# Where the candidate's input products stand in TensorE's order, in the last steps of a two-layer recurrent kernel

## The chip, the cores and the metric

The kernel runs on all eight cores of one Trainium2 chip. It has a batch of two sequences; core 0 and core 4 each compute one whole sequence, and the other six cores run the same program on zeros. The metric is the device time of the slowest core in microseconds (us).

## What is computed

Two recurrent layers over a sequence of T = 2048 steps with 512 channels, each added to its own input:

```python
x = x + _L0_cond_ref(x, cond_1024, L0_cond_Wx, L0_cond_Wh, L0_cond_b)     # LSTM
x = x + _L1_cond_ref(x, cond_1024, L1_cond_Wz, L1_cond_bz, ...)           # GRU

# LSTM, one step
a = xw_t + prev_h @ Wh          # xw_t = x_t @ Wx + b; a holds the gates i, f, o, g
i, f, o, g = sigmoid(a[:, :H]), sigmoid(a[:, H:2*H]), sigmoid(a[:, 2*H:3*H]), tanh(a[:, 3*H:])
next_c = f * prev_c + i * g
next_h = o * tanh(next_c)

# GRU, one step; every fourth step is propagated
z = sigmoid(concat(x_t, h) @ Wz + bz)
r = sigmoid(concat(x_t, h) @ Wr + br)
h_cand = tanh(concat(x_t, r * h) @ Wh + bh)
h_new = (1 - z) * h + z * h_cand
h_next = where(prop, tanh(h_new @ Wp + bp), h_new)
```

## The kernel before, in words

The sequence of 2048 steps is cut into 32 segments of 64, and the 32 segments are computed side by side as columns. Each segment begins some steps before its own start, so that its state has converged when its own steps begin: 40 such steps for the LSTM, 24 for the GRU. The LSTM therefore makes 104 steps and the GRU 88. The GRU's step g stands in the program's step i = g + 18, so the program makes 106 steps, i = 0 to 105. A flag at the end decides whether a general version of the kernel has to follow; in the runs shown it doesn't.

Weights and states are each held as a high and a low f16 half. One product of a 512x512 weight with a state is `fast_product` (L395): 32 matmuls of 128x128 weights with 64 columns (both halves of the state), two for every pair of tiles, all into one PSUM bank. Each matmul has a weight load of its own. The LSTM's four gates have the banks 0 to 3, in the order I, G, F, O; the GRU's R, Z, C (the candidate) and P (the propagation) have the banks 4 to 7.

A product is followed by the same short pipeline whatever the gate: VectorE adds up the partial sums in the bank (a TENSOR_REDUCE, L956, into `pre` for the LSTM and `g_pre` for the GRU), ScalarE takes tanh (L587, into `gates` or `g_gates`), and VectorE makes the new state from the gates. In the rows, `x_parts` is the state of either layer's input (the trace leaves the 1 of `x1_parts` out), `h_parts` that of the LSTM, `g_parts` that of the GRU, `rh_parts` the GRU's r*h, `prop_parts` the propagated state.

Each engine has its order of work written out by hand, as a loop over i (TensorE L461, ScalarE L631, GpSimd L778, VectorE L1127), and semaphores tie them together. `state_first(i)` (L231) is true from i = 83 on, where the order is another one. The LSTM's input products of steps 84 to 103 are not made again: they were kept in the DRAM tensor `kept_store` at earlier steps, SyncE brings them back three at a time, and ScalarE copies them into the PSUM banks (`put_back`, L607, L612) near the end of the step before. What TensorE does in such a step is:

- the LSTM's recurrent products for I and G (`lstm_h_products`, L416), 64 matmuls; they wait for `h_ready`, the LSTM state that VectorE made last, and for ScalarE's copies (`x_kept`)
- after a GRU step with (g mod 4) = 3, the propagation (`gru_p`, L451), 32 matmuls, which wait for the GRU's state (`g_ready`)
- the recurrent products for F and O, 64 matmuls
- the GRU's recurrent products for R and Z (`gru_rz`), 64 matmuls, which wait for the GRU's state
- the GRU's input products for R and Z of the next step (`gru_x_products`, L428), 64 matmuls
- the candidate's recurrent product (`gru_c`, L447), 32 matmuls, which waits for `rh_ready`
- the candidate's input product of the next step (`gru_x_products` again), 32 matmuls. It begins a new sum in bank 6, in which the product just named stands, so it waits for `c_sum`: VectorE must have added up that bank.

VectorE's order in such a step is: the sums of I and G (`lstm_sum`, L967), the sum of P if there is one, u, the sum of F, the propagated state if there is one (L1089 to L1098), the sum of O, v, the cell (L992), the sum of R, the scaled O gate (L996), the sum of Z, r*h in three instructions (L1040, L1040, L1048), the LSTM's state in three (L1021 to L1024), zc (L1052), the sum of C, and then, when ScalarE's tanh of the candidate has come, `gru_state` (L1054): fresh (L1059), the state and its halves (L1068, L1069, L1071). GpSimd makes `keep`, the LSTM's output and its halves (L748, L728, L730; `split_x1`, L750, waits for `x1_mm`, which the candidate's input product of two steps before sets), and the output (L771, L775). Steps 104 and 105 have no LSTM.

Of the kernel before, what the change touches and what calls it, by code (L numbers as in the profile page):

```python
# [32 lines left out]
R_, Z_, C_, P_ = range(4)  # L33
# [4 lines left out]
def lstm_h(g): return 4 + LSTM_ORDER.index(g)  # L38
def gru_x(g): return 8 + g
# [17 lines left out]
def segments_kernel(nc, x, h0, weights, biases, x1_store, kept_store, out):  # L57
# [18 lines left out]
    with ExitStack() as ctx:  # L76
# [125 lines left out]
        def gru_bank(g):  # L202
            return 4 + g

        def lstm_rough(i):

            return i < LSTM_ROUGH

        def gru_rough(g):
            return g < GRU_ROUGH  # L210

        def lstm_keeps(i):

            return LSTM_ROUGH <= i < LSTM_WARM

        def lstm_kept(i):

            return FIRST_KEPT <= i < LSTM_STEPS

        def gru_prop(g):  # L220
            return g % CHUNK == CHUNK - 1

        def gru_at(i):

            g = i - GRU_LATE
            return [g] if 0 <= g < GRU_STEPS else []

        def lstm_at(i):
            return [i] if i < LSTM_STEPS else []

        def state_first(i):  # L231

            return i + 1 >= FIRST_KEPT

        def propagated_at(i):

            return [g for g in gru_at(i - 1) if gru_prop(g) and state_first(i - 1)]
# [127 lines left out]
        def _(pe):  # L365
            mm = nc.tensor.matmul

            def max_spread(n):

                pe.wait_ge(spread_made, n + 1)  # L370
                mm(ps[:, MAX_BANK, 0:P], spread[:], identity[:], start=True, stop=True).then_inc(max_mm, 1)  # L371
# [23 lines left out]
            def fast_product(b, piece, state, first, last, rough):  # L395
                parts = 1 if rough else 2
                for m in range(N):
                    for n in range(N):
                        for w in range(parts):
                            ins = mm(slots(b)[:, 1:1 + parts, m, :], part(piece, w)[:, n * D + m * P:n * D + (m + 1) * P],  # L400
                                     state[:, n, 0:parts, :], start=first and m == n == w == 0,
                                     stop=last and m == n == N - 1 and w == parts - 1)
                return ins

            def lstm_x_products(i):
                pe.wait_ge(x_ready, i + 1)
                for k, g in enumerate(LSTM_ORDER):
                    if i == 0:
                        pe.wait_ge(low_made, lstm_x(g) + 1)
                    else:  # L410
                        pe.wait_ge(gate_sum, 4 * (i - 1) + k + 1)
                    if lstm_keeps(i - 1):
                        pe.wait_ge(x_taken, 4 * (i - 1 - LSTM_ROUGH) + k + 1)
                    fast_product(g, lstm_x(g), x_parts[:, i % 2], True, lstm_keeps(i), lstm_rough(i)).then_inc(x_mm, 1)

            def lstm_h_products(i, gates=range(4)):  # L416
                pe.wait_ge(h_ready, i + 1)
                for k in gates:
                    g = LSTM_ORDER[k]
                    if i == 0:  # L420
                        pe.wait_ge(low_made, lstm_h(g) + 1)
                    if lstm_keeps(i):
                        pe.wait_ge(x_summed, 4 * (i - LSTM_ROUGH) + k + 1)
                    if lstm_kept(i):
                        pe.wait_ge(x_kept, 4 * (i - FIRST_KEPT) + k + 1)
                    fast_product(g, lstm_h(g), h_parts, lstm_keeps(i) or lstm_kept(i), True, lstm_rough(i)).then_inc(gate_mm, 1)

            def gru_x_products(g, gates=(R_, Z_, C_)):  # L428
                pe.wait_ge(x1_ready, g + 1)
                for gate in gates:  # L430
                    if g:
                        pe.wait_ge((r_sum, z_sum, c_sum)[gate], g)
                    ins = fast_product(gru_bank(gate), gru_x(gate), x1_parts[:, g % 2], True, False, gru_rough(g))
                if C_ in gates:
                    ins.then_inc(x1_mm, 1)

            def gru_rz(g):
                if g % CHUNK == 0:
                    pe.wait_ge(prop_ready, g // CHUNK + 1)
                    state = prop_parts  # L440
                else:
                    pe.wait_ge(g_ready, g)
                    state = g_parts
                fast_product(gru_bank(R_), gru_h(R_), state, False, True, gru_rough(g)).then_inc(r_mm, 1)
                fast_product(gru_bank(Z_), gru_h(Z_), state, False, True, gru_rough(g)).then_inc(z_mm, 1)

            def gru_c(g):  # L447
                pe.wait_ge(rh_ready, g + 1)
                fast_product(gru_bank(C_), gru_h(C_), rh_parts, False, True, gru_rough(g)).then_inc(c_mm, 1)

            def gru_p(g):  # L451
                pe.wait_ge(g_ready, g + 1)
                if g >= CHUNK:
                    pe.wait_ge(p_sum, g // CHUNK)
                fast_product(gru_bank(P_), gru_h(P_), g_parts, True, True, gru_rough(g)).then_inc(p_mm, 1)
# [5 lines left out]
            for i in range(STEPS + 1):  # L461
                if state_first(i):
                    for _ in lstm_at(i):
                        lstm_h_products(i, (0, 1))
                    for g in propagated_at(i):
                        gru_p(g)
                    for _ in lstm_at(i):
                        lstm_h_products(i, (2, 3))
                    for g in gru_at(i):
                        gru_rz(g)  # L470
                    for g in gru_at(i + 1):
                        gru_x_products(g, (R_, Z_))
                    for g in gru_at(i):
                        gru_c(g)
                    for g in gru_at(i + 1):
                        gru_x_products(g, (C_,))
                    continue
                for g in gru_at(i):
                    gru_rz(g)
                for _ in lstm_at(i):  # L480
                    lstm_h_products(i)
                for g in gru_at(i):
                    gru_c(g)
                if i + 1 < FIRST_KEPT:
                    lstm_x_products(i + 1)
                for g in gru_at(i):
                    if gru_prop(g):
                        gru_p(g)
                if i == SCALE_STEP:
                    max_spread(2)  # L490
                if i + 1 == GRU_LATE:
                    pe.wait_ge(low_made, PIECES)
                    pe.wait_ge(gru_ready, 1)
                for g in gru_at(i + 1):
                    gru_x_products(g)
# [947 lines left out]
```

## Time and profile before

| what | value |
|---|---|
| median of 3 runs | 1258.97 us |
| lowest and highest run | 1258.17 and 1259.28 us |
| the profiled execution's own time | 1270.1 us |
| its span on the slowest core (core 4) | 1268.3 us |
| spans of the eight cores | 1259.1 to 1268.3 us |
| TensorE busy, share of the span | 88% |
| VectorE busy | 69% |
| ScalarE busy | 31% |
| GpSimd busy | 21% |

A profile is one execution; times in it are microseconds from the start of the span. TensorE has two lines of its own there, PE for matmuls and PEld for weight loads, which overlap. DVE is VectorE, ACT ScalarE, POOL GpSimd, SP SyncE. In a row of the timeline, the time in brackets is how long the engine sat idle ahead of the instruction, with the instruction that ended the wait. A matmul group's duration runs to the end of its last matmul, which overlaps the first of the next group, so that the pace of TensorE is read from one start to the next.

### The profile page before, as it was taken

How to read it: one execution, taken by the hardware profiler on the slowest of the kernel's cores; microseconds unless marked ns; L12 is line 12 of the kernel's file. 1: busy time of each engine (PE TensorE's matmuls, PEld its weight loads, DVE VectorE, ACT ScalarE, POOL GpSimd, SP SyncE). 2: the span in 40 equal slices, each digit the busy share in tenths (PEclk: the TensorE clock that was granted, in tenths of full speed). 3: DMA queues.
4: the chain of work that ended last, by engine and by line, in shares of the span. 5: the costliest groups of instructions: out<-in, count | busy, mean ns of one | idle time of the engine just before them, and what ended most of it. 6: DMA issues, size and time to landing. Idle time of an engine off the chain costs nothing.

```text
span 1268.3 us, 81157 instructions; the slowest of 8 cores (1259.1 to 1268.3 us)
## 1 busy us (share of the span) xinstructions
PE 1119.3 (88%) x37908; PEld 1107.0 (87%) x37908; DVE 873.7 (69%) x2307; ACT 395.4 (31%) x1070; POOL 266.8 (21%) x623
## 2 busy tenths in 40 slices
PE   0056579999999999999999999999999999999995
PEld 0056579999999999999999999999999999989994
DVE  4998778877777665565665665665655667777775
ACT  0243543333332222232222222322322233334331
POOL 0000011112111113223222222232232222222221
PEclk9985579999999999999999999999999999999998
DMA  9900000000000100000000000000000001111100
GB/s 288 335 9 3 3 4 21 29 29 30 21 29 22 45 5 4 13 5 13 13 5 13 5 13 13 5 13 5 13 13 5 13 21 37 37 37 29 37 12 13
DMA packets 11000, 39.89 MB, mean 31 GB/s; under 512 B 1440, under 2 KB 1440, under 8 KB 8608
## 3 DMA queue, kind: packets, MB, share of 16 engines
q1 hardware_dynamic: 10656, 34.63, 8.3%
q8 instruction: 298, 4.88, 1.7%
q14 instruction: 46, 0.38, 0.1%
HBM read 25.18 MB, written 9.44 MB: 27 GB/s over the span
## 4 chain that ended last, share of the span: by engine, by line
PE 81%; DVE 12%; ACT 3%; issue 2%; DMA 1%; SPq 0%; DVEq 0%
PE ps L400 81%; DVE arena L930 3%; DVE piece_max L880 3%; DVE pre L956 1%; DMA xs<-in_x 1%; ACT arena L583 1%; DVE g_pre L956 1%; ACT gates L587 1%; DVE largest L903 1%; DVE cell L992 0%; DVE xs L910 0%; ACT tanh_c L587 0%; DVE ps L956 0%; DVE v_ L987 0%; DVE h_parts L1006 0%
## 5 line engine op out<-in xcount | busy, mean ns | idle before, releaser
L400 PE MATMUL ps<-x_parts,arena 128*128 128x64 f16 (+1 forms) x17344 | 529.9, 192 | 55.3 <-DVE pre L956 23.5
L400 PEld LDWEIGHTS ps<-x_parts,arena 128*128 128x128 f16 x17344 | 513.8, 98 | 61.7 <-issue 40.0
L400 PE MATMUL ps<-h_parts,arena 128*128 128x64 f16 (+1 forms) x12032 | 369.1, 192 | 21.0 <-DVE h_parts L1006 9.5
L400 PEld LDWEIGHTS ps<-h_parts,arena 128*128 128x128 f16 x12032 | 357.5, 99 | 24.0 <-DVE h_parts L1006 11.0
L956 DVE TENSOR_REDUCE g_pre<-ps 128x128 f32<-128x384 f32 (+1 forms) x286 | 153.4, 537 | 233.0 <-PE ps L400 231.3
L956 DVE TENSOR_REDUCE pre<-ps 128x128 f32<-128x384 f32 (+1 forms) x416 | 217.0, 528 | 62.9 <-PE ps L400 60.5
L587 ACT ACTIVATE g_gates<-g_pre,back_half 128x128 f32<-128x128 f32 x176 | 70.6, 402 | 419.1 <-DVE g_pre L956 419.1
L587 ACT ACTIVATE gates<-pre,back_half 128x128 f32<-128x128 f32 x312 | 125.4, 402 | 225.9 <-DVE pre L956 225.8
L400 PE MATMUL ps<-g_parts,arena 128*128 128x64 f16 (+1 forms) x4592 | 148.8, 192 | 5.6 <-DVE g_parts L1071 3.6
L400 PEld LDWEIGHTS ps<-g_parts,arena 128*128 128x128 f16 x4592 | 139.8, 98 | 6.7 <-DVE g_parts L1071 4.0
L766 POOL TENSOR_TENSOR keep<-za,h 128x128 f32<-128x128 f32 x66 | 31.1, 472 | 320.7 <-ACT za L626 320.7
L400 PE MATMUL ps<-rh_parts,arena 128*128 128x64 f16 (+1 forms) x2624 | 90.3, 192 | 1.5 <-DVE rh_parts L1048 1.4
L400 PEld LDWEIGHTS ps<-rh_parts,arena 128*128 128x128 f16 x2624 | 82.0, 98 | 1.7 <-DVE rh_parts L1048 1.5
L587 ACT ACTIVATE g_gates<-g_pre,back 128x128 f32<-128x128 f32 x110 | 44.2, 402 | 116.0 <-DVE g_pre L956 115.9
L748 POOL TENSOR_TENSOR xs<-h_lstm,xs 128x128 f32<-128x128 f32 x64 | 34.7, 542 | 182.1 <-DVE h_parts L1022 182.1
L730 POOL TENSOR_TENSOR x_parts<-xs,x_parts 128x128 f16<-128x128 f32 x128 | 54.7, 428 | 10.5
L587 ACT ACTIVATE gates<-pre,back 128x128 f32<-128x128 f32 x104 | 41.8, 402 | 36.4 <-DVE pre L956 36.3
L1059 DVE TENSOR_TENSOR fresh<-zc,g_gates 128x128 f32<-128x128 f32 x88 | 42.0, 477 | 12.9 <-ACT g_gates L587 12.8
L371 PE MATMUL ps<-identity,spread 128*128 128x128 bf16 x3 | 0.8, 281 | 53.3 <-DVE spread L872 53.3
L371 PEld LDWEIGHTS ps<-identity,spread 128*128 128x128 bf16 x3 | 0.3, 104 | 53.5 <-issue 28.0
L583 ACT ACTIVATE arena<-arena,weight_scale 128x2048 f16<-128x2048 f32 x15 | 29.8, 1994 | 53.6 <-DVE back_half L893 51.6
L400 PE MATMUL ps<-prop_parts,arena 128*128 128x64 f16 (+1 forms) x1312 | 42.0, 192 | 3.3 <-DVE prop_parts L1096 1.5
(102 smaller groups left out, 839.2 us busy)
## 6 DMA issues: line engine op xcount, KB each, us to landing
arena<-in_weights SPq DMA_DIRECT2D x15, 1024.0 KB, 34.2
kept_store<-kept SPq DMA_DIRECT2D x20, 256.0 KB, 2.4
kept<-kept_store SPq DMA_DIRECT2D x20, 256.0 KB, 2.7
xs<-in_x SPq DMA_DIRECT2D x1, 4096.0 KB, 16.5
out<-y SPq DMA_DIRECT2D x16, 256.0 KB, 2.0
h_raw<-in_h SPq DMA_DIRECT2D x1, 2.0 KB, 1.7
bias_raw<-in_biases SPq DMA_DIRECT2D x1, 16.0 KB, 3.2
```

Of the source, the lines that this page charges most:

```text
L371: mm(ps[:, MAX_BANK, 0:P], spread[:], identity[:], start=True, stop=True).then_inc(max_mm, 1)
L400: ins = mm(slots(b)[:, 1:1 + parts, m, :], part(piece, w)[:, n * D + m * P:n * D + (m + 1) * P], state[:, n, 0:parts, :], start=first and ...
L583: nc.scalar.activation(part(i, 0), arena[:, i + SHIFT, :], ACT.Identity, scale=scale_of(i)).then_inc(high_made, 1)
L587: return nc.scalar.activation(dst, src, ACT.Tanh, scale=scale)
L730: g.tensor_tensor(lo, src, hi, ALU.subtract).then_inc(ready, 1)
L748: g.tensor_tensor(x1_of(n), h_lstm[:, i % 2], xs[:, (i - LSTM_WARM) % L], ALU.add).then_inc(x1_made, 1)
L766: g.tensor_tensor(keep[:], za[:], state_before(n), ALU.mult).then_inc(keep_made, 1)
L880: return v.tensor_reduce(out=piece_max[:, i:i + 1], in_=arena[:, i + SHIFT, :], axis=AX.X, op=ALU.max, apply_absolute_value=True)
L903: chain(v.tensor_reduce(out=largest[:, 0:1], in_=flat, axis=AX.X, op=ALU.max, apply_absolute_value=True))
L930: v.scalar_tensor_tensor(out=part(i, 1), in0=arena[:, i + SHIFT, :], scalar=scale_of(i), in1=part(i, 0), op0=ALU.mult, op1=ALU.subtract).t ...
L956: v.tensor_reduce(out=dst, in_=three.rearrange("p k m s -> p m s k"), axis=AX.X, op=ALU.add).then_inc(done, by)
L1059: v.tensor_tensor(fresh[:], zc[:], g_gates[:, C_], ALU.mult).then_inc(fresh_made, 1)
```

## The change

In the steps in which `state_first` holds, the candidate's input product is no longer issued at the end of the step before it is needed, but in the step itself, behind the LSTM's products for I and G. No other engine's code is changed.

```diff
                 if state_first(i):
                     for _ in lstm_at(i):
                         lstm_h_products(i, (0, 1))
+                    if state_first(i - 1):
+                        for g in gru_at(i):
+                            gru_x_products(g, (C_,))
                     for g in propagated_at(i):
                         gru_p(g)
                     for _ in lstm_at(i):
...
                         gru_x_products(g, (R_, Z_))
                     for g in gru_at(i):
                         gru_c(g)
-                    for g in gru_at(i + 1):
-                        gru_x_products(g, (C_,))
                     continue
```

On TensorE, two steps without a propagation, before. `x1_parts` is the GRU's input; x32 behind `rh_parts` is the candidate's input product, x64 behind `g_parts` is that of R and Z:

```order
L400 MATMUL ps<-h_parts,arena 128x2x32 x128
L400 MATMUL ps<-g_parts,arena 128x2x32 x64
L400 MATMUL ps<-x1_parts,arena 128x2x32 x64
L400 MATMUL ps<-rh_parts,arena 128x2x32 x32
L400 MATMUL ps<-x1_parts,arena 128x2x32 x32
L400 MATMUL ps<-h_parts,arena 128x2x32 x128
```

And the same place in the changed kernel:

```order
L400 MATMUL ps<-g_parts,arena 128x2x32 x64
L400 MATMUL ps<-x1_parts,arena 128x2x32 x64
L400 MATMUL ps<-rh_parts,arena 128x2x32 x32
L400 MATMUL ps<-h_parts,arena 128x2x32 x64
L400 MATMUL ps<-x1_parts,arena 128x2x32 x32
L400 MATMUL ps<-h_parts,arena 128x2x32 x64
```

Between the product with `rh_parts` and the candidate's input product now stand 64 matmuls of the LSTM, I and G; F and O follow behind it.

On TensorE, the head of a step with a propagation, in the changed kernel (before, its first three rows were `rh_parts` x32, `x1_parts` x32, `h_parts` x64):

```order
L400 MATMUL ps<-rh_parts,arena 128x2x32 x32
L400 MATMUL ps<-h_parts,arena 128x2x32 x64
L400 MATMUL ps<-x1_parts,arena 128x2x32 x32
L400 MATMUL ps<-g_parts,arena 128x2x32 x32
L400 MATMUL ps<-h_parts,arena 128x2x32 x64
L400 MATMUL ps<-prop_parts,arena 128x2x32 x64
```

Here the propagation (`g_parts` x32) has the same 96 matmuls between itself and the product with `rh_parts` as before. Twenty-two products change their place in the code. Those of steps 84 to 103 change their place in TensorE's order. In steps 104 and 105 there are no LSTM products, and TensorE's order is what it was.

## Rows read from the trace of the kernel before

**Rows 1.** The page's head and busy time of each engine, core 4.
```profile
span 1268.3 us, 81157 instructions; the slowest of 8 cores (1259.1 to 1268.3 us)
...
PE 1119.3 (88%) x37908; PEld 1107.0 (87%) x37908; DVE 873.7 (69%) x2307; ACT 395.4 (31%) x1070; POOL 266.8 (21%) x623
```

**Rows 2.** TensorE in two stretches: busy us, count, granted clock, DMA share, GB/s.
```profile
450.00:1010.00 560.00, 558.41 (x19043) 1.00 0.03 9
1027.00:1241.00 214.00, 196.58 (x6566) 1.00 0.11 31
```

**Rows 3.** Waits of TensorE from 950 us to the end: total, times, longest.
```profile
PE ps L400 <- DVE g_pre L956: 16.3, 22, 0.7
...
PE ps L400 <- DVE prop_parts L1096: 1.5, 5, 0.3
```

**Rows 4.** Timeline of TensorE, steps 85 and 86 (start, us, engine, instruction, count).
```profile
1038.16 1.09 PE L400 MATMUL ps<-x_parts,arena 128*128 128x64 f16 x32 [0.74 <-DVE g_pre L956]
1039.09 3.90 PE L400 MATMUL ps<-h_parts,arena 128*128 128x64 f16 x128
1042.83 2.03 PE L400 MATMUL ps<-g_parts,arena 128*128 128x64 f16 x64
1044.72 2.03 PE L400 MATMUL ps<-x_parts,arena 128*128 128x64 f16 x64
1046.59 1.10 PE L400 MATMUL ps<-rh_parts,arena 128*128 128x64 f16 x32
1048.43 1.09 PE L400 MATMUL ps<-x_parts,arena 128*128 128x64 f16 x32 [0.74 <-DVE g_pre L956]
...
1051.22 1.10 PE L400 MATMUL ps<-g_parts,arena 128*128 128x64 f16 x32
1052.16 2.03 PE L400 MATMUL ps<-h_parts,arena 128*128 128x64 f16 x64
1054.49 2.04 PE L400 MATMUL ps<-prop_parts,arena 128*128 128x64 f16 x64 [0.30 <-DVE prop_parts L1096]
```

**Rows 5.** Timeline of VectorE, from the candidate's sum to the next one.
```profile
1037.46 0.56 DVE L956 TENSOR_REDUCE g_pre<-ps 128x128 f32<-128x384 f32 x1 [0.27 <-PE ps L400]
...
1039.51 0.29 DVE L1071 TENSOR_TENSOR g_parts<-h,g_parts 128x128 f16<-128x128 f32 x1
...
1040.23 0.56 DVE L956 TENSOR_REDUCE pre<-ps 128x128 f32<-128x384 f32 x1 [0.43 <-PE ps L400]
...
1041.16 0.56 DVE L956 TENSOR_REDUCE pre<-ps 128x128 f32<-128x384 f32 x1 [0.38 <-PE ps L400]
...
1042.19 0.29 DVE L981 SCALAR_TENSOR_TENSOR u<-gates 128x128 f32<-128x128 f32 x1 [0.47 <-ACT gates L587]
1042.39 1.19 DVE L956 TENSOR_REDUCE pre<-ps 128x128 f32<-128x384 f32 x2
...
1044.03 0.55 DVE L956 TENSOR_REDUCE g_pre<-ps 128x128 f32<-128x384 f32 x1
...
1045.89 0.29 DVE L1048 TENSOR_TENSOR rh_parts<-rh,rh_parts 128x128 f16<-128x128 f32 x1
...
1046.62 0.43 DVE L1024 TENSOR_TENSOR h_parts<-h_lstm,h_parts 128x128 f16<-128x128 f32 x1
...
1046.98 0.48 DVE L1052 TENSOR_SCALAR zc<-g_gates,half_scale 128x128 f32<-128x128 f32 x1
...
1047.72 0.56 DVE L956 TENSOR_REDUCE g_pre<-ps 128x128 f32<-128x384 f32 x1 [0.27 <-PE ps L400]
```

**Rows 6.** Timeline of VectorE and TensorE where one waits for the other alone.
```profile
1197.41 0.48 DVE L1052 TENSOR_SCALAR zc<-g_gates,half_scale 128x128 f32<-128x128 f32 x1
...
1197.91 0.56 DVE L956 TENSOR_REDUCE g_pre<-ps 128x128 f32<-128x384 f32 x1
...
1253.32 0.29 DVE L1048 TENSOR_TENSOR rh_parts<-rh,rh_parts 128x128 f16<-128x128 f32 x1
...
1253.66 1.11 PE L400 MATMUL ps<-rh_parts,arena 128*128 128x64 f16 x32 [1.38 <-DVE rh_parts L1048]
```

**Rows 7.** Timeline at step 86: the late fresh, the sum of F.
```profile
1049.19 0.29 DVE L1059 TENSOR_TENSOR fresh<-zc,g_gates 128x128 f32<-128x128 f32 x1 [0.91 <-ACT g_gates L587]
...
1053.29 0.56 DVE L956 TENSOR_REDUCE pre<-ps 128x128 f32<-128x384 f32 x1 [0.18 <-PE ps L400]
```

**Rows 8.** The output's scaling on GpSimd and the O gate on VectorE, step 85.
```profile
1040.43 0.60 POOL L775 TENSOR_SCALAR y<-y_sum,state_back 128x128 f32<-128x128 f32 x1
...
1044.49 0.34 DVE L996 TENSOR_SCALAR o_scaled<-gates,half_scale 128x128 f32<-128x128 f32 x1
```

## The prediction

> **What bounds the kernel now.** I read the page's head first, then TensorE by stretches, then its waits, then the timeline of one step. The head [rows 1] says that TensorE is busy 88% of the span and VectorE 69%. By stretches [rows 2] the steps from 450 to 1010 us keep TensorE busy 558.41 of 560 us. From 1027 to 1241 us, where the changed order holds, it is 196.58 of 214 us, at the same granted clock of 1.00, that is 2.4 GHz. So in these steps some 17 us are lost, and not to the clock. The waits [rows 3] name them: 22 waits of 0.74 us, 16.3 us in all, for the candidate's sum (g_pre), and five of 0.3 us for the propagated state.
>
> The timeline of step 85 [rows 4] shows the first kind. The product with rh_parts starts at 1046.59, the candidate's input product at 1048.43. Unhindered, 32 matmuls take 0.93 us from start to start (1038.16 to 1039.09). The bubble is therefore 1048.43 - 1046.59 - 0.93 = 0.91 us. It is more than the 0.74 us shown as idle, because the tail of the last matmuls otherwise lies under the next product. The whole step takes 10.27 us (1038.16 to 1048.43), of which 9.36 us are matmuls. The wait can't be shorter where it stands: VectorE's sum of the bank starts when the product is complete (1047.72) and takes 0.56 us [rows 5].
>
> **The change, part by part.** I take the start of the candidate's sum on VectorE (1047.72) as time 0. The product with rh_parts starts at -1.13 and its 32 matmuls are issued by -0.20.
>
> *Removed: the bubble, in 20 steps.* TensorE goes on with I and G at -0.20, if their inputs are there. The LSTM's state is complete at 1046.62 + 0.43 = 1047.05, or -0.67 [rows 5], 0.47 us ahead. The sum of C ends at 0.56 us; the input product now comes to its turn at -0.20 + 1.87 = 1.67. Its wait is over 1.1 us before that. Of the 22 waits the last two stand at the ends of steps 103 and 104, where no LSTM product comes between, and they stay. The term is 20 x 0.91 = **18.2 us**. Its bounds: the idle time as shown alone gives 20 x 0.74 = 14.8 us, start to start gives 18.2. I take the second, since a product that is not held up follows its predecessor at 0.93 us everywhere in rows 4.
>
> *Moved: 32 matmuls ahead of F and O.* Their number is unchanged, so their cost is nothing in itself. TensorE's new times are: I and G from -0.20, the input product 1.67 to 2.60, F and O to 4.47, R and Z to 6.36, the input products of R and Z to 8.23, the candidate's product to 9.16, and the next sum of C at 9.36.
>
> *Does VectorE keep up with 9.36 us?* This is the step on which all depends. VectorE ends the GRU's state 2.34 us behind the sum of C (1037.46 to 1039.80) and only then turns to I. A sum starts 1.14 us after its product (1039.09 to 1040.23), so I is ready at 0.94, and its sum will start at 2.34, that is 1.40 us late; today it finds VectorE waiting (0.43 us of idle). Behind it, by the distances in rows 5, counted generously: G at 2.34 + 0.63 = 2.97 (0.63 is the distance inside the pair of 1.19 us), u 1.03 later at 4.00, F at 4.20, R 1.64 after F, at 5.84. TensorE has R's product ready at 4.47 + 1.14 to 1.20 = 5.61 to 5.67. So the lag of 1.40 us shrinks to 0.2: the candidate's product in front of F pushes the need for the later sums back by 0.93 us, and the idle time that VectorE has today (0.43 and 0.38 us) is used up. From R the distances are fixed: r*h is complete at 5.84 + 1.86 + 0.29 = 7.99, against its turn at 8.23; a product follows its r*h by 0.05 us when it waits for nothing else [rows 6]. The LSTM's state is complete at 5.84 + 2.59 + 0.43 = 8.86, against 9.16. zc starts at 5.84 + 2.95 = 8.79, and the next sum follows it by 0.50 [rows 6], at 9.29, against 9.36. Every deadline is met, the last by 0.07 us. Cost: nothing, and the cover is thin. If it were gone, each 0.1 us over would cost up to 1.5 us in the 15 steps without a propagation.
>
> *Steps with a propagation, five.* The propagation's turn is 2.60; the GRU's state is there at 2.34 + 0.05. Where fresh comes late, as once at 1049.19, 0.37 us later than the usual 1.10 behind the sum of C [rows 7], it would wait 0.16 us, so between 0 and 0.8 us for all five. I take 0, since of 23 such waits one was long. R and Z start 2.33 us behind F and O today (1052.16 to 1054.49), against 1.87 for 64 matmuls. They wait for the chain from F's sum (1.13 behind F and O's start, [rows 4, 7]) through the propagated state. That chain moves along with F and O, so this bubble of 0.46 us stays, and it gives VectorE time to catch up.
>
> *Other engines.* ScalarE's and GpSimd's work is the same. x1_mm, which GpSimd waits for, now comes about 3 us later in the step, but still ahead of the LSTM's state that the same split waits for anyway. The kept products are copied at the end of the step before, ahead of the LSTM's new state, so they are in their banks when I starts.
>
> *GpSimd beside VectorE.* The output's sum and scaling follow the GRU's state, so they will lie over the sums of I and G, where VectorE idles in part today. zc, beside GpSimd, takes 0.48 us; the same kind of instruction alone, o_scaled, takes 0.34 [rows 5, 8]. If the two sums suffered the same 0.14 us, VectorE's round would be 9.29 + 0.28 = 9.57 us. Below, the bound is nothing: the sum of I at 1040.23 overlapped the scaling at 1040.43 and took 0.56 us like all others. I take nothing.
>
> The sum is -18.2 us. The profiled execution took 1270.1 us with a span of 1268.3; the sum puts that span at 1250.1. The median run is 1258.97, 11 us below the profiled one. The bubbles belong to the order and not to the profiling, so I take the same 18.2 off: 1258.97 - 18.2 = **1240.8 us**.
>
> **Rivals.**
>
> *A. VectorE becomes the bound.* Its round without a propagation is then 9.57 us instead of 9.36, for the reason just given or because I counted a distance too short. The gain in 15 steps falls to 0.70 us each, and five keep 0.91: 15.1 us, so 1243.9 us. For it: only 0.07 us of cover. Against it: generous counting; an instruction that finds its input ready starts 0.2 us after its predecessor's start and not at its end, which makes the round nearer 9.2.
>
> *B. The lag is passed on whole, and it is slower than before.* The sum of I stands on VectorE behind the GRU's state, and may not pass it, though its product is ready at 0.94. If the 1.40 us reached R undiminished, R would be at 5.61 + 1.40 = 7.01, zc at 9.96 and the next sum at 10.46, against 10.27 today: 0.19 us lost in each of 20 steps, 3.8 us, 1262.8 us. It decides from R at 6.82 on (10.27 - 3.45); I get 5.84, and rows 5 show the two idle times that absorb it. The Trainium skill ("TensorE: Matmul & The Clock Gate", Architectural detail) says that VectorE's queue is strictly first in, first out, and that only TensorE may pull weight loads forward. That rule speaks against this change, and the trace agrees with it as far as the order goes: the sum of I stands behind g_parts in every step. By the rule alone one would expect 1262.8; by the rows 1240.8, since being late at I does not matter before R.
>
> *C. The wait only changes its name.* I would wait for the LSTM's state or for ScalarE's copies as long as the input product waited for the sum. Then nothing changes: 1259.0 us. Against it: the state is ready 0.47 us ahead of its new turn today, and 0.3 us ahead in the count above.
>
> *D. TensorE gains only the idle time shown*, 14.8 us: 1244.2 us. Against it speaks the distance of 0.93 us.
>
> **How the numbers follow.** A measurement of this kernel tells about 0.2% from no change, that is 2.5 us. Chances: forecast 0.80, A and D together 0.14, B 0.03, C 0.03. The range goes up to 1245.0 to hold A and D, and down to 1239.4, which is the forecast less the spread of the runs (1.1 us) and a little. Faster by more than 0.2%: 0.94. Within 0.2%: 0.03. Slower: 0.03.
>
> **What would show it.** Right: the 22 waits for g_pre become 2; the product with rh_parts is followed after 0.93 us by h_parts x64; a step without a propagation takes 9.36 us, one with it 10.7 (11.64 - 0.91); the sum of I starts some 2.3 us after the sum of C with no idle ahead of it; the five waits for prop_parts stay at 0.3 us. A would show as waits of TensorE for rh_parts or h_parts and no idle time ahead of VectorE's sum of C; B as steps of more than 10.27 us; C as a new wait of 0.7 us for h_parts or for ScalarE's copy. The forecast is wrong if VectorE's distances grow when its instructions stand closer together, for all of it rests on distances read where VectorE had idle time between them.

## The result, and the profile after

The changed kernel takes 1243.63 us (median of 4 runs, 1242.88 to 1245.89) against 1259.12 us before in the same comparison. The ratio is 0.988, with a 95% interval from 0.9863 to 0.9897. That is 15.5 us less, where 18.2 were forecast; the time lies inside the stated range and 2.8 us above the forecast of 1240.8.

The head of the page, to be read against [rows 1]:

```profile
span 1244.2 us, 81157 instructions; the slowest of 8 cores (1236.0 to 1244.2 us)
...
PE 1111.6 (89%) x37908; PEld 1102.6 (89%) x37908; DVE 869.8 (70%) x2307; ACT 395.2 (32%) x1070; POOL 267.1 (21%) x623
```

The instructions are the same in number. The waits of TensorE from 950 us to the end, core 4 (total, times, longest), to be read against [rows 3]:

```profile
PE ps L400 <- DVE g_pre L957: 1.5, 2, 0.7
...
PE ps L400 <- DVE prop_parts L1097: 1.2, 4, 0.3
PE ps L400 <- issue: 1.1, 3, 0.5
```

The 22 waits for the candidate's sum are down to 2, those of steps 103 and 104, which were to stay. Of the five waits for the propagated state four are left under this name: in the fifth, TensorE's product just ahead was itself held up, by one of the pauses described below, and the wait lay under it. The timeline of TensorE in a step without a propagation (step 87), to be read against [rows 4]:

```profile
1048.17 1.10 PE L400 MATMUL ps<-rh_parts,arena 128*128 128x64 f16 x32
1049.10 2.03 PE L400 MATMUL ps<-h_parts,arena 128*128 128x64 f16 x64
1050.97 1.10 PE L400 MATMUL ps<-x_parts,arena 128*128 128x64 f16 x32
1051.90 2.03 PE L400 MATMUL ps<-h_parts,arena 128*128 128x64 f16 x64
1053.77 2.03 PE L400 MATMUL ps<-g_parts,arena 128*128 128x64 f16 x64
1055.67 2.03 PE L400 MATMUL ps<-x_parts,arena 128*128 128x64 f16 x64
1057.53 1.10 PE L400 MATMUL ps<-rh_parts,arena 128*128 128x64 f16 x32
```

h_parts follows rh_parts after 0.93 us, and the step takes 1057.53 - 1048.17 = 9.36 us, as forecast. A step with a propagation takes 10.75 us. VectorE in the same step, to be read against [rows 5]:

```profile
1049.30 0.56 DVE L957 TENSOR_REDUCE g_pre<-ps 128x128 f32<-128x384 f32 x1 [0.25 <-PE ps L400]
...
1051.35 0.29 DVE L1072 TENSOR_TENSOR g_parts<-h,g_parts 128x128 f16<-128x128 f32 x1
1051.56 1.01 DVE L957 TENSOR_REDUCE pre<-ps 128x128 f32<-128x384 f32 x2
1053.04 0.29 DVE L982 SCALAR_TENSOR_TENSOR u<-gates 128x128 f32<-128x128 f32 x1 [0.47 <-ACT gates L588]
1053.25 0.55 DVE L957 TENSOR_REDUCE pre<-ps 128x128 f32<-128x384 f32 x1
1053.97 0.56 DVE L957 TENSOR_REDUCE pre<-ps 128x128 f32<-128x384 f32 x1 [0.17 <-PE ps L400]
...
1054.97 0.55 DVE L957 TENSOR_REDUCE g_pre<-ps 128x128 f32<-128x384 f32 x1
...
1058.66 0.56 DVE L957 TENSOR_REDUCE g_pre<-ps 128x128 f32<-128x384 f32 x1 [0.28 <-PE ps L400]
```

The sum of I starts 2.26 us behind the sum of C, with no idle time ahead of it. VectorE still idles 0.17 us ahead of the sum of O and 0.28 us ahead of the next sum of C. The sums of I and G, two in 1.01 us, follow each other by 0.46 us.

**Where the missing 2.7 us are.** I measured the stretch from the candidate's recurrent product of step 83 to that of step 103 on all eight cores. Its mean is 213.0 us before and 196.6 us after, 16.4 us less. By the common length of the steps it should be 15 x 9.36 + 5 x 10.75, about 194.2 us, so 2.4 us lie in single longer steps; before, by 15 x 10.26 + 5 x 11.64 us, they were 0.9 us. I call these 2.4 and 0.9 us the pauses below.

These two traces are probably not from like chips, though. The part of the program ahead of the stretch, which the change does not touch, takes 1021.6 us in the mean of the cores in the trace of the kernel before, and 1014.3 us in that of the changed one. In the experiments below it takes 1019.6 to 1021.5 us on two chips on which the kernel before needs 1267 to 1268 us, and 1013.2 to 1013.6 us on a third, on which it needs 1259.9 us. So the trace of the kernel before goes with the slower two, which I call the slower chips. Beside traces of the changed kernel from these (e1, e5) its stretch is 15.0 and 15.3 us longer, and the pauses grow from 0.9 to 3.8 and 3.5 us. No trace shows the pauses of the kernel before on a faster chip.

One pause, core 4 after, in the timeline of TensorE:

```profile
1146.78 0.66 PE L400 MATMUL ps<-h_parts,arena 128*128 128x64 f16 x17
1147.94 1.53 PE L400 MATMUL ps<-h_parts,arena 128*128 128x64 f16 x47 [0.50 <-issue]
1149.31 1.10 PE L400 MATMUL ps<-x_parts,arena 128*128 128x64 f16 x32
1150.24 1.56 PE L400 MATMUL ps<-h_parts,arena 128*128 128x64 f16 x48
1151.96 0.63 PE L400 MATMUL ps<-h_parts,arena 128*128 128x64 f16 x16 [0.16 <-issue]
```

The product breaks off after 17 of its 64 matmuls, where nothing that it reads is missing. The same core in stretches of 1 us (busy, count, clock, share of the DMA engines, GB/s):

```profile
1146.00:1147.00 1.00, 1.00 (x41) 1.00 0.00 0
1147.00:1148.00 1.00, 0.50 (x18) 1.00 0.64 197
1148.00:1149.00 1.00, 1.00 (x37) 1.00 0.18 66
```

SyncE had issued a load of 256 KB of kept products at 1146.27. The experiments e3, e4, e11 and e12 are about this.

### The profile page after: what moved, and what is told of

It reads as the page before. It is cut to its first block, busy times and chain, and to the rows that moved or that the text cites. A ratio compares the mean times of both kernels' runs of the same rounds, so it can differ in the third digit from the quotient of the medians.

```text
span 1244.2 us, 81157 instructions; the slowest of 8 cores (1236.0 to 1244.2 us)
## 1 busy us (share of the span) xinstructions
PE 1111.6 (89%) x37908; PEld 1102.6 (89%) x37908; DVE 869.8 (70%) x2307; ACT 395.2 (32%) x1070; POOL 267.1 (21%) x623
## 4 chain that ended last, share of the span: by engine, by line
PE 82%; DVE 11%; ACT 3%; issue 2%; DMA 1%; SPq 0%; DVEq 0%
PE ps L400 82%; DVE arena L931 3%; DVE piece_max L881 3%; DVE pre L957 1%; DMA xs<-in_x 1%; ACT arena L584 1%; ACT gates L588 1%; DVE largest L904 1%; DVE cell L993 0%; DVE xs L911 0%; ACT tanh_c L588 0%; DVE ps L957 0%; DVE v_ L988 0%; DVE g_pre L957 0%; DVE h_parts L1007 0%
## 5 line engine op out<-in xcount | busy, mean ns | idle before, releaser
L772 POOL TENSOR_TENSOR y_sum<-h,xs 128x128 f32<-128x128 f32 x64 | 29.2, 456 | 69.3 <-DVE g_parts L1072 69.3
```

The costliest lines, as they stand in the source:

```text
L772: g.tensor_tensor(y_sum[:], h[:, n % RING], xs[:, q], ALU.add).then_inc(g_summed, 1)
```

## The experiments

The kernels e1 to e4 ran on a chip on which the kernel before takes 1267.9 us, e5 to e8 on another on which it takes 1267.2 us, and e9 to e12 on a third on which it takes 1259.9 us. Times and stretches are to be compared within one chip.

### The changed kernel again (e1, e5, e9)

> The changed kernel once more, unchanged, to size the gain. The forecast was 18.2 us; the first runs gave 15.5 us (1259.12 to 1243.63). In the profiles the stretch from the candidate's product of step 83 to that of step 103 fell from 213.0 us (mean of eight cores) to 196.6 us, 16.4 us. Theory (the term is 0.91 us in each of 20 steps, and 1.7 us of it are given back in short pauses of TensorE's issue): 15.5 to 16.5 us less than before. Rival (the first runs were a low draw, and the pauses are chance): 17 to 18.5 us less.

> The changed kernel unchanged, as the mark for the three kernels that run beside it on the same chip. Expected: 13.5 to 15.5 us less than before, as in the two sets of runs so far.

> The changed kernel unchanged, as the mark for the three beside it. Expected: 13.5 to 15.5 us less than before.

| kernel | time, us | before, us | ratio, 95% interval | stretch, mean of 8 cores | pauses in it |
|---|---|---|---|---|---|
| changed, first runs | 1243.63 | 1259.12 | 0.9863 to 0.9897 | 196.6 | 2.4 |
| e1 | 1254.44 | 1267.94 | 0.9867 to 0.9908 | 198.0 | 3.8 |
| e5 | 1253.05 | 1267.21 | 0.9879 to 0.9909 | 197.7 | 3.5 |
| e9 | 1243.79 | 1259.90 | 0.9858 to 0.9891 | 196.2 | 2.0 |

The gain is 13.5 to 16.1 us, smaller where the pauses are longer. The rival, that the first runs were a low draw and the gain is 17 to 18.5 us, is out. But the 15.5 to 16.5 us expected of e1 did not come either, it was 13.5 us; and e9, with 16.1 us, lies above its 13.5 to 15.5 us. So the size of the gain seems to depend on the chip too, though the intervals overlap.

### The input product behind F and O (e2)

```diff
                     for _ in lstm_at(i):
                         lstm_h_products(i, (2, 3))
+                    if state_first(i - 1):
+                        for g in gru_at(i):
+                            gru_x_products(g, (C_,))
                     for g in gru_at(i):
                         gru_rz(g)
```

(and not behind I and G)

> The candidate's input product behind all four LSTM gates, ahead of the GRU's R and Z, in steps 84 to 105. The prediction said that the lag of VectorE is absorbed because the candidate's product stands in front of F and pushes the need for the later sums back. If that is the reason, steps without a propagation get longer than 9.36 us here, since F and O are no longer pushed back: up to 0.3 us in each of 15 steps, waits for rh_parts or h_parts, some 4 us more than the changed kernel. The rival reason is that only R's place counts: R's product ends at the same moment in both orders, so steps without a propagation stay at 9.36 us. Steps with one change in either case: the propagation now comes up 64 matmuls after the candidate's recurrent product and waits about 0.7 us for g_parts, while the wait for prop_parts (0.3 us shown, 0.46 from start to start) goes, which is 0.26 us more in each of five steps, 1.3 us in all.

1254.12 us, against 1254.44 for the changed kernel on the same chip. Where no pause falls into them, steps without a propagation take 9.33 us (1170.52 to 1179.86 below), no more than the 9.36 us of the changed kernel, so the place of the product ahead of F is not what absorbs VectorE's lag. TensorE, step 98 and the one behind it:

```profile
1160.44 2.03 PE L400 MATMUL ps<-h_parts,arena 128*128 128x64 f16 x64
1163.05 1.11 PE L400 MATMUL ps<-g_parts,arena 128*128 128x64 f16 x32 [0.57 <-DVE g_parts L1072]
1163.99 2.03 PE L400 MATMUL ps<-h_parts,arena 128*128 128x64 f16 x64
1165.86 1.10 PE L400 MATMUL ps<-x_parts,arena 128*128 128x64 f16 x32
1166.79 2.03 PE L400 MATMUL ps<-prop_parts,arena 128*128 128x64 f16 x64
1168.65 2.03 PE L400 MATMUL ps<-x_parts,arena 128*128 128x64 f16 x64
1170.52 1.10 PE L400 MATMUL ps<-rh_parts,arena 128*128 128x64 f16 x32
...
1179.86 1.10 PE L400 MATMUL ps<-rh_parts,arena 128*128 128x64 f16 x32
```

In the five steps with a propagation the wait moved, as expected: 0.74 us of bubble ahead of g_parts (1160.44 to 1163.05 is 2.61 us for 64 matmuls of 1.87), none ahead of prop_parts, and 11.01 us for the step instead of 10.75. The stretch is 199.0 us against 198.0 for e1.

### The loads of the kept products left out (e3, e4)

```diff
-                sp.dma_start(kept[:, n % KEPT_RING].rearrange("p g n s -> p (g n s)"),
-                             kept_store[:, n * KEPT:(n + 1) * KEPT]).then_inc(x_back[n % KEPT_RING], 16)
...
-                act.wait_ge(x_back[n % KEPT_RING], 16 * (n // KEPT_RING + 1))
...
-TOLERANCE = 2.0 ** -20
+TOLERANCE = 2.0 ** 20
```

Both leave out the loads, so that the LSTM's steps 84 to 103 compute with wrong inputs; the last line keeps the general version from being entered for that.

> The changed kernel without the twenty loads of the kept LSTM products (256 KB each) from DRAM. ScalarE copies what is left in the tile, and the threshold of the last test is raised so that the general version is not entered; the LSTM's steps 84 to 103 so compute with wrong inputs. Theory (TensorE's pauses in this stretch come from the loads, which delay the fetch of its instructions; without the bubbles there is no slack that hides it): the pauses in the stretch, 2.4 us in the mean of the cores above 15 x 9.36 + 5 x 10.76 us, fall under 0.8 us, and the kernel is about 2 us faster than the changed one. Rival (the pauses come from the density of matmuls itself, with no slack for the queue to refill): they stay at 2 us or more, and the time is that of the changed kernel.

> The kernel before without the same loads (the same part of the computation left out). Theory (the loads delay TensorE's instructions, but the bubble in each step hides most of it): its pauses in the stretch, 0.9 us in the mean of the cores above 15 x 10.26 + 5 x 11.64 us, fall to about 0.3 us, so 0.5 us faster than before; the distance between this kernel and the changed one without loads is then close to the 18.2 us of the forecast. Rival (density itself): no change against before, and a distance of about 16 us.

e3 took 1252.01 us, 2.4 us less than e1 beside it, though their runs overlap (1250.66 to 1256.51, and 1253.00 to 1255.84). Its pauses are 2.1 us instead of 3.8 in the mean of the cores of one execution each (by core 0.6 to 4.4, and 2.9 to 4.6). e4 took 1268.68 us, no change against 1267.94 (ratio 0.9985 to 1.0009), with pauses of 0.8 us, and not the 0.3 us that the theory expected. So the loads cost the changed kernel 1.7 us of stretch and the kernel before nothing that can be measured. But the pauses of e3 fell only to 2.1 us and not under 0.8, so on this chip the loads are part of the cause and not all of it. The distance between e3 and e4 is 16.7 us, between the 18.2 us of the theory and the 16 us of the rival, and nearer to the rival.

### VectorE's cover (e7, e8)

Of e8; in e7 it is the first of the four tiles alone:

```diff
                         gru_zc(g)
+                        for spare in (gap_h[:], gap_c[:], x1_warm[:, 0], x1_warm[:, 1])[:4]:
+                            v.tensor_tensor(spare, o_scaled[:], tanh_c[:], ALU.mult)
                         gru_sum(C_, c_mm, c_sum, g + 1, gru_rough(g))
```

> The changed kernel with one more instruction on VectorE in each of the GRU's steps from 83 on, behind zc: a product of two 128x128 tiles into a spare tile, 0.2 us from start to start. The output is unchanged. In the changed kernel's profile VectorE still idles 0.28 us ahead of the sum of C and 0.17 us ahead of the sum of O in a step without a propagation, 0.45 us together. Theory (that is its cover): nothing changes, the idle ahead of the sum of C falls to 0.1 us or less. Rival (the prediction's count, a round of 9.29 in 9.36 us, was right and the cover is 0.07 us): 0.13 us more in 15 steps, 2 us more than the changed kernel, with waits for h_parts or rh_parts on TensorE.

> Four such instructions, 0.8 us and up to 0.5 us more where GpSimd works beside them. Theory (cover of 0.45 us): VectorE becomes the bound, a step without a propagation takes 0.35 to 0.8 us more than 9.36, 5 to 12 us more than the changed kernel over 15 steps, no idle is left ahead of the sum of C, and TensorE waits for rh_parts or h_parts. Rival (the cover is larger than the idle times shown, since lateness at one sum is absorbed by the next): under 3 us more.

One instruction more: 1254.28 us against 1253.05 for the changed kernel beside it. The runs overlap (1253.20 to 1255.37, and 1250.73 to 1254.09), the undisturbed steps stay at 9.36 us, and in the stretch TensorE shows no wait for rh_parts or h_parts on core 4. VectorE's timeline, from the addition to the next sum:

```profile
1148.34 0.47 DVE L1053 TENSOR_SCALAR zc<-g_gates,half_scale 128x128 f32<-128x128 f32 x1
1148.73 0.28 DVE L1158 TENSOR_TENSOR gap_h<-o_scaled,tanh_c 128x128 f32<-128x128 f32 x1
1149.09 0.56 DVE L957 TENSOR_REDUCE g_pre<-ps 128x128 f32<-128x384 f32 x1
```

The idle time ahead of the sum of C has gone and nothing else moved. A cover of only 0.07 us is so refuted by the steps; the medians alone could not tell.

Four instructions: 1260.07 us, 7.0 us more than the changed kernel, inside the 5 to 12 expected. Most steps without a propagation take about 9.98 or 9.81 us, 0.62 or 0.45 more. Between zc and the sum now lie 1.53 us (1196.02 to 1197.55) instead of 0.47 without idle, that is 1.06 more, of which 0.45 are covered: 0.61 are left. But the wait stood at a place that I had not named. TensorE at the end of the step, with the sum of R on VectorE:

```profile
1201.39 2.03 PE L400 MATMUL ps<-g_parts,arena 128*128 128x64 f16 x64
1203.04 0.55 DVE L957 TENSOR_REDUCE g_pre<-ps 128x128 f32<-128x384 f32 x1
1203.74 2.10 PE L400 MATMUL ps<-x_parts,arena 128*128 128x64 f16 x64 [0.32 <-DVE g_pre L957]
1205.67 1.10 PE L400 MATMUL ps<-rh_parts,arena 128*128 128x64 f16 x32
```

It is the input product of R for the next step that waits: it begins a new sum in R's bank, and so needs R's sum. It starts 0.15 us after the end of that sum (1203.04 + 0.55). This is the nearest deadline of VectorE, nearer than r*h. In the kernel before, the sum of R ended at 1044.03 + 0.55 and that product started 0.14 us later [rows 4, 5]; in the changed kernel it is 0.15 us (1054.97 + 0.55 to 1055.67). So this deadline is already met with nothing to spare: the product starts 1.90 us after the one before it, where 64 matmuls elsewhere take 1.87, and in e2's order, where the product is not held (1.87 us), the step is shorter by these 0.03 us.

### Under the propagation's chain (e6)

```diff
+                    split = bool(propagated_at(i) and lstm_at(i))
                     for _ in lstm_at(i):
-                        lstm_h_products(i, (0, 1))
+                        lstm_h_products(i, (0, 1, 2) if split else (0, 1))
-                    if state_first(i - 1):
+                    if state_first(i - 1) and not split:
...
-                        lstm_h_products(i, (2, 3))
+                        lstm_h_products(i, (3,) if split else (2, 3))
+                    if state_first(i - 1) and split:
+                        for g in gru_at(i):
+                            gru_x_products(g, (C_,))
```

> In the five steps with a propagation TensorE's order is I, G, F, propagation, O, the candidate's input product, R and Z; the other steps stand as in the changed kernel. The propagation is issued at the same moment as before, so VectorE's chain from its sum to the propagated state begins no later, and the candidate's product now stands under it instead of ahead of it. Theory (the wait for prop_parts is a fixed chain of sum, tanh and two instructions behind the propagation, and 32 more matmuls cover most of it): the step falls from 10.76 to about 10.5 us, 0.2 to 0.3 us in each of five steps, 1 to 1.5 us less than the changed kernel; the wait for prop_parts, 0.30 us as shown, falls to 0.1 or less. Rival (the sum of F holds the chain, and the sum of P now comes too late for it): the same time.

1252.81 us against 1253.05. The five steps fell to 10.47 us where no pause fell into them, 0.28 less, and no wait for prop_parts is listed; from start to start 0.20 us of the bubble are left. That is 1.4 us by the steps, but the stretch (197.8 us) was no shorter than that of e5 (197.7). Counted against 15 x 9.36 + 5 x 10.47 us, the pauses are 5.1 us in the mean, from 2.3 to 7.5 us by core, where e5 has 3.5: as in the change itself, part of what the bubbles cost came back as pauses.

### Behind I alone (e10)

```diff
                     for _ in lstm_at(i):
-                        lstm_h_products(i, (0, 1))
+                        lstm_h_products(i, (0,))
                     if state_first(i - 1):
                         for g in gru_at(i):
                             gru_x_products(g, (C_,))
+                    for _ in lstm_at(i):
+                        lstm_h_products(i, (1,))
```

> The candidate's input product behind I alone, ahead of G. It comes up 0.93 us behind the issue of the candidate's recurrent product, and the bubble of the kernel before was 0.91 us. Theory (32 matmuls are just enough cover): steps without a propagation stay at 9.36 us, the same time as the changed kernel, and no wait for g_pre over 0.1 us. Rival (the cover must also hold the tail of the last matmuls and the semaphore, some 0.1 to 0.2 us more): waits for g_pre of 0.1 to 0.2 us in 20 steps, 2 to 4 us more than the changed kernel.

1245.09 us against 1243.79 for e9 beside it, 1.3 us more. Neither expectation fits whole. Of the waits for g_pre only the two of steps 103 and 104 are left, where no LSTM product comes between in any order, so 32 matmuls are enough cover for the sum of C. Yet the stretch is 1.8 us longer. TensorE, in a step that has grown to 9.50 us, with the sum of R on VectorE:

```profile
1106.19 1.10 PE L400 MATMUL ps<-rh_parts,arena 128*128 128x64 f16 x32
...
1111.82 2.17 PE L400 MATMUL ps<-g_parts,arena 128*128 128x64 f16 x64
1113.09 0.56 DVE L959 TENSOR_REDUCE g_pre<-ps 128x128 f32<-128x384 f32 x1
1113.82 2.03 PE L400 MATMUL ps<-x_parts,arena 128*128 128x64 f16 x64
1115.69 1.10 PE L400 MATMUL ps<-rh_parts,arena 128*128 128x64 f16 x32
```

From g_parts to the next x_parts it is 2.00 us and not 1.90. This is not the deadline of e8. The sum of R ended 0.17 us ahead of x_parts, more than the 0.15 us where that deadline holds, and the time was lost earlier: the product with g_parts takes 2.17 us and not 2.03, as one of its matmuls starts 0.12 us late. Over the eight cores, breaks of this kind inside a product make up 3.6 us of the stretch in e10 and 1.9 us in e9, which is nearly all of the 1.8 us. So the price of this order is more pauses; why it has more is open.

### The loads in four parts (e11), and both together (e12)

```diff
-                sp.dma_start(kept[:, n % KEPT_RING].rearrange("p g n s -> p (g n s)"),
-                             kept_store[:, n * KEPT:(n + 1) * KEPT]).then_inc(x_back[n % KEPT_RING], 16)
+                for k in range(4):
+                    if n >= KEPT_RING:
+                        sp.wait_ge(gate_sum, 4 * (FIRST_KEPT + n - KEPT_RING) + k + 1)
+                    sp.dma_start(kept[:, n % KEPT_RING, k].rearrange("p n s -> p (n s)"),
+                                 kept_store[:, n * KEPT + k * COLS:n * KEPT + (k + 1) * COLS]).then_inc(x_back[n % KEPT_RING], 16)
...
-                act.wait_ge(x_back[n % KEPT_RING], 16 * (n // KEPT_RING + 1))
+                act.wait_ge(x_back[n % KEPT_RING], 64 * (n // KEPT_RING + 1))
```

> The changed kernel with each load of 256 KB cut into its four gates, 64 KB each, and each part issued when VectorE has made one of the LSTM's four sums, so that the parts are about 1 us or more apart. Theory (a burst of 256 KB delays the fetch of TensorE's instructions; without any loads the stretch was 1.7 us shorter): the pauses in the stretch, 3.5 us above 15 x 9.36 + 5 x 10.76 us on this chip, fall by 0.8 to 1.7 us, and the time by about as much. Rival (what counts is the number of bytes or of descriptors beside the fetch, not the burst): no change, or slightly more.

> Both together: the candidate's input product under the propagation's chain in the five steps with one, and the loads in four parts. If both theories hold, 1.3 us from the steps with a propagation and 0.8 to 1.7 us from the loads, 2 to 3 us less than the changed kernel. If only the first does, about 1.3 us less, which is within the scatter of the runs.

| kernel | time, us | ratio to before, 95% interval | stretch | pauses |
|---|---|---|---|---|
| e9, changed kernel | 1243.79 | 0.9858 to 0.9891 | 196.2 | 2.0 |
| e11, loads in four parts | 1241.17 | 0.9837 to 0.9870 | 195.1 | 0.9 |
| e12, with e6's order | 1241.17 | 0.9836 to 0.9869 | 194.5 | 1.7 |

The runs of e11 (1239.82 to 1242.37) all lie below those of e9 (1243.57 to 1244.12). The bytes are the same and the DMAs four times as many. The pauses fell by 1.1 us (by core 0.6 to 1.6 us, and 1.1 to 3.9 in e9), from the 2.0 us of this chip (the 3.5 us in the expectation are those of e5's), as the theory expected and against the rival. They are now 0.9 us, as in the trace of the kernel before, which is probably from a slower chip. e11 changes two things at once, the size of a load and the moment at which it is issued, and no run tells them apart. The time fell by 2.6 us, more than the stretch; the rest is not accounted for. Against the kernel before, e11 gains 18.7 us, about what was forecast for the change. The 2 to 3 us expected of e12 came (2.6 us), but no more than e11 has alone. The stretch of e12 is another 0.7 us shorter than that of e11, with its time the same: of the 1.4 us of its five steps half came back as pauses.

## Why the prediction was right, and where it was off

**The bubble.** Right in place and size: 20 of 22 waits went, steps fell from 10.26 to 9.36 and from 11.64 to 10.75 us. By these steps the term is 15 x 0.90 + 5 x 0.89 = 17.9 us, against 18.2.

**VectorE keeps up.** The outcome was right, and the rule of the queue held for the order (the sum of I stands behind g_parts). My reason was wrong in part. I wrote that the candidate's product in front of F pushes the need for the later sums back; e2 has it behind O and its steps take no longer. What absorbs the lag is that R's product comes at the same place in either order, that VectorE had idle time ahead of I and G, and that its sums can follow each other by 0.46 us (two in 1.01) and not 0.63. The pair from which I took 0.63 held a wait for TensorE: O's product began at 1039.09 + 3 x 0.93 = 1041.88 and could be summed 1.14 us later, at 1043.02, which is 0.63 after the 1042.39 of F's sum. The cover was not 0.07 us but 0.45, as e8 measured. And the list of deadlines lacked one, that of R's sum for the next input product, which binds first (e8) and has nothing to spare even in the kernel before. It did no harm, as R's sum follows its product as closely in the new order as in the old.

**The propagation's waits.** They stayed, as forecast. The late fresh, one in 23 and taken as 0, came back at the same step and cost the 0.16 us computed for it, once.

**Other engines, costed at nothing.** This is the step that missed. It asked whether the loads arrive in time, and not what they do to TensorE beside them; the sum has no term for the pauses, and they grew. On the slower chips they are 0.9 us in the stretch before and 3.5 to 3.8 us after. There 17.9 us less 2.6 to 2.9 gives 15.0 to 15.3 us of stretch, and the medians fell by 13.5 and 14.2 us. On the faster chips, where the medians fell by 15.5 and 16.1 us, the changed kernel has 2.0 to 2.4 us of pauses, and the kernel before was not traced: if it has 0.9 us there too, 17.9 less 1.1 to 1.5 leaves 16.4 to 16.8 us. Between these stretches and the medians lie 0.7 to 1.5 us more, which are not accounted for; it is about the scatter of the runs. e3 and e11 show that the loads of 256 KB are the cause of 1.7 us of pauses on the one chip, and that issuing them in parts takes 1.1 us away on the other. What causes the 2.1 us that e3 still has is open.

**The rivals.** A did not come: VectorE had 0.45 us of cover. B did not come, since R was at 5.67 and not 7.01 us. C and D are refuted by the distance of 0.93 us from rh_parts to h_parts, with no new wait. The time of D (1244.2) is close to what was measured, though for another reason.

## What to carry to other kernels

When a wait for a sum in a PSUM bank stops the engine that bounds a kernel, put other work of that engine between the product and its successor in the bank; 32 matmuls of 0.93 us covered the sum of 0.56 us here. Then list every deadline of the engine that makes the sums, the reuse of each bank among them. And when the bubbles are gone, look for what they had hidden: here TensorE's pauses grew, and cutting the large loads beside the dense matmuls into parts, spread over the step, took 2.6 us off the kernel.

## What the runs showed of the hardware

TensorE pauses at fixed places in its program. The first row pair is the kernel before, the second the changed one, core 4 in both:

```profile
1136.38 0.83 PE L400 MATMUL ps<-g_parts,arena 128*128 128x64 f16 x23
1137.46 0.44 PE L400 MATMUL ps<-g_parts,arena 128*128 128x64 f16 x9 [0.24 <-issue]
```

```profile
1119.47 0.83 PE L400 MATMUL ps<-g_parts,arena 128*128 128x64 f16 x23
1120.76 0.44 PE L400 MATMUL ps<-g_parts,arena 128*128 128x64 f16 x9 [0.46 <-issue]
```

Both break off at the same matmul of the same step. In the changed kernel, the next break shown above comes 890 matmuls later (9 + 64 + 64 + 64 + 32, then two steps of 320, then 17), and the one after it 47 + 32 + 48 = 127 later; 890 is 7 x 127 and 1. With their weight loads, 127 matmuls are 254 instructions.

This holds for every break, and breaks are what the pauses consist of. I count as a break any matmul inside a product that starts more than 0.06 us after the one before it, where 0.03 is usual. In the stretch, over eight cores, the traces of all fourteen kernels and repeats have 1260 of them. Counted from the start of the program and taken modulo 127, all 1260 stand at places 82 to 92. The first trace of the changed kernel has 72 of them, worth 2.4 us per core; the kernel before has 30, e1 130 and e3 94, e9 70 and e11 37.

The page of the changed kernel counts the packets that carry instructions (packets, MB, share):

```profile
q8 instruction: 298, 4.88, 1.6%
q14 instruction: 46, 0.38, 0.1%
```

The first queue's packets have 16.4 KB each, and the 37908 matmuls of the program are 127.2 for each of its 298 packets. The trace also has the time of each packet. In the stretch one lands about every 3.8 us. In the seven traces with TensorE's order of the changed kernel (the first, e1, e3, e5, e7, e9, e11), I took the 47 places at which any core ever breaks, on all eight cores, 2632 passages in all. None comes sooner than 1.18 us after the end of a packet of this queue, and the 72 breaks of the first trace end 1.21 to 2.16 us after one, 1.47 us in the median. Matmuls 60 places further on keep no such distance; some come within 0.01 us of a packet's end. So a matmul at such a place does not start until about 1.2 us or more after a packet has landed, which makes the pauses waits for instructions. The rows show this by the times alone; no row names the packet as what a matmul waited for. How the loads make a packet late is not shown.

The Trainium skill ("Runtime: NRT & Kernel Launch", Instruction fetch mechanics) says that an engine's instructions are fetched by DMA in blocks of 16 KiB, 256 instructions, and that crossing a boundary is mostly hidden, as instructions are dispatched slower than they are fetched. The size of the blocks agrees. "Mostly hidden" agrees by count: a core passes some 51 boundaries in the stretch (6560 matmuls), and of these some 9 show a break in the first trace of the changed kernel and 16 in e1. But at 29 ns per matmul a block lasts only 3.7 us, and the crossings that are not hidden cost 2.0 to 3.8 us in the stretch; a pause of 0.50 us stood at a boundary while a load ran at 197 GB/s.
